# Second graph layer: every eighth batch of edge tiles by one-hot products instead of gathers

### What is the reference?

```python
x = layernorm(x + L0(x, w1, w2, a, src, dst))      # attention over the edges
x = layernorm(x + L1(x, edge_weight, edges))       # the second layer, below

def L1(features, edge_weights, edges):
    msgs = features[src] * edge_weights[:, None]
    enhanced = segment_sum(msgs, tgt)              # one row of sums per node
    counts = maximum(segment_sum(edge_weights, tgt), 1e-8)
    enhanced = enhanced / counts[:, None]
    mask = (counts > 1e-8)[:, None]
    return features * (1 - 0.3 * mask) + enhanced * (0.3 * mask)
```

### What was edited?

In the second layer the rows of the last batch of every eight (50 batches, 200 edge tiles) are not gathered. x1 is kept in SBUF as two parts in the fp32r format, a rounded high part and the remainder. SyncE loads the batch's 512 source numbers into all partitions, ScalarE casts them, and VectorE compares them with the numbers of each of the 49 node tiles ("picks", 128x512, a ring of seven). TensorE multiplies each pick with the node tile's 256 columns (high and low side by side), four products for each node tile, 196 for each such batch, summed in PSUM; ScalarE and VectorE join the halves into the row slots. This work is cut into eight parts, one between the sums of each batch. The weighted one-hots of all steps move from VectorE to ScalarE (square, relu, scale). The node sums have one accumulator in place of an even and an odd one, so each addition waits for the one ahead of it. The loop has one lap less in hardware and four groups more unrolled.

```diff
+    SHARED = E_LAPS * RING * J // (2 * J)
+    FULL_LAPS = E_LAPS - 1
+    PARTS = 2 * J
+    CUTS = [NT * i // PARTS for i in range(PARTS + 1)]
+    OHS = 7
...
+        acc1 = flat_hj[:, 0:NA * W1].rearrange("p (t w) -> p t w", w=W1)
+        x1_parts_r = nc.alloc_sbuf_tensor_at("x1_parts", [P, NT, 2, C], fp32r, offset=acc_at)
+        x1_parts = x1_parts_r[:, :, :, :].bitcast(fp32)
+        picks = nc.alloc_sbuf_tensor_at("picks", [P, OHS, B * P], fp32r, offset=x_at)
+        shared_src = ST[:, :, :].bitcast(i32)
+        shared_id = [weighted[:, :], logits[:, :, :, :].rearrange("p r h k -> p (r h k)")]
...
+        def groups1(engine, one):
+            groups(engine, one, FULL_LAPS)
+            for g in range(FULL_LAPS * RING, NG):
+                one((0, g))
+        def is_shared(G, j):
+            return G[1] % 2 == 1 and j == J - 1 and not (isinstance(G[0], int) and half(G) >= SHARED)
+        def part_of(G, j):
+            odd = G[1] % 2
+            target = half(G) + odd
+            if isinstance(G[0], int) and not 0 <= target < SHARED:
+                return None
+            part = j + (0 if odd else J)
+            return target, G[1] // 2 + odd, range(CUTS[part], CUTS[part + 1])
...
+            def bring_shared(G):
+                if G[1] % 2 == 0:
+                    if isinstance(G[0], int) and half(G) >= SHARED:
+                        return
+                    buf = G[1] // 2 % 2
+                    if not early(G, 4):
+                        sp.wait_ge(id_made, half(G) - 1)
+                    first = half(G) * (2 * J * B) + (2 * J - 1) * B
+                    sp.dma_start(shared_src[:, buf, :].rearrange("p (o k e) -> p o k e", o=1, k=B),
+                                 edge_rows[ds(first, B), 0:P].rearrange("(o k) e -> o k e", o=1).to_broadcast([P, B, P])) \
+                        .then_inc(shared_in[buf], 16)
...
+                        if rnd == 1 and is_shared(G, j):
+                            continue
...
+                    if is_shared(G, j):
+                        pe.wait_ge(share_rows, half(G) + 1)
+                    elif not (isinstance(G[0], int) and number(G) * J + j >= EB):
+                        pe.wait_ge(rows_in[slot(G) // K][j], (lap(G) + (NG // RING + 1)) * (16 * B))
+                    pe.wait_ge(S1_ready, number(G) * J + (j + 1))
...
+                    share(G, j)
+            def share(G, j):
+                if part_of(G, j) is None:
+                    return
+                target, buf, tiles = part_of(G, j)
+                U = psU[buf % 2]
+                for t in tiles:
+                    if t == 0 and not early(G, 3):
+                        pe.wait_ge(share_rows, target - 1)
+                    pe.wait_ge(pick_ready, target * NT + (t + 1))
+                    for e in range(B):
+                        mm = pe.matmul(U[:, e, :], picks[:, t % OHS, e * P:e * P + P],
+                                       x1_parts_r[:, t, :, :].rearrange("p h c -> p (h c)"),
+                                       start=(t == 0 and e % 2 == 0), stop=(t == NT - 1), skip_group_check=True)
+                    mm.then_inc(pick_used, 1)
+            pe.wait_ge(src_turned, len(turn_banks))
+            pe.wait_ge(low_made, CHUNKS)
+            for j in range(J):
+                share((0, -1), j)
...
+            def squares1(G, j):
+                act.wait_ge(local1_ready, number(G) * 2 + 2)
+                if not early(G, RING):
+                    act.wait_ge(sums1_ps, number(G) * (2 * J) + (2 * (j + 1) - 2 * RING * J))
+                for k in range(j * B, j * B + B):
+                    op = act.activation(S[:, slot(G) + k, :], neg_iota[:, :], ACT.Square, scale=-1.0,
+                                        bias=neg_local_g[:, parity(G), k:k + 1])
+                op.then_inc(square1_done, 1)
+            def flags1(G, j):
+                s0 = slot(G) + j * B
+                act.wait_ge(square1_done, number(G) * J + (j + 1))
+                act.activation(S[:, s0:s0 + B, :], S[:, s0:s0 + B, :], ACT.Relu, scale=-1.0, bias=one_col[:, :]).then_inc(relu1_done, 1)
+            def weigh1(G, j):
+                act.wait_ge(relu1_done, number(G) * J + (j + 1))
+                for k in range(j * B, j * B + B):
+                    op = act.activation(S[:, slot(G) + k, :], S[:, slot(G) + k, :], ACT.Copy, scale=weight_g[:, parity(G), k:k + 1])
+                op.then_inc(S1_ready, 1)
+            def make_id(G, target, turn, buf):
+                act.wait_ge(shared_in[buf], (turn + 1) * 16)
+                if not early(G, 2):
+                    act.wait_ge(pick_ready, (target - 1) * NT)
+                act.activation(shared_id[buf], shared_src[:, buf, :], ACT.Copy).then_inc(id_made, 1)
+            def take_shared(G):
+                s0 = slot(G) + (J - 1) * B
+                act.wait_ge(pick_used, half(G) * NT + NT)
+                act.wait_ge(sums1_ps, number(G) * (2 * J))
+                act.activation(rows[:, s0:s0 + B, 0:C], psU[G[1] // 2 % 2][:, :, 0:C], ACT.Copy).then_inc(share_half, 1)
+            def weave1(G):
+                if not early(G, 1) and is_shared(near(G, -1), J - 1):
+                    take_shared(near(G, -1))
+                if G[1] % 2 == 0 and not (isinstance(G[0], int) and half(G) + 1 >= SHARED):
+                    make_id(G, half(G) + 1, G[0] + (G[1] // 2 + 1) // 2, (G[1] // 2 + 1) % 2)
+                for j in range(J):
+                    squares1(G, j)
+                    if not (early(G, 1) and j == 0):
+                        weigh1(*((G, j - 1) if j else (near(G, -1), J - 1)))
+                    flags1(G, j)
...
+                            act.activation(x1_parts_r[:, chunk(c - 1), 0, :], x_sb[:, chunk(c - 1), :], ACT.Copy).then_inc(high_made, 1)
...
-            def onehot1(G, j, i):
-                n = number(G) * (2 * J) + (2 * j + i + 1)
-                if not early(G, RING):
-                    dve.wait_ge(sums1_ps, n - 2 * RING * J)
-                for k in range(j * B + 2 * i, j * B + 2 * i + 2):
-                    op = dve.tensor_scalar(S[:, slot(G) + k, :], neg_iota[:, :], neg_local_g[:, parity(G), k:k + 1],
-                                           weight_g[:, parity(G), k:k + 1], ALU.is_equal, ALU.mult)
-                op.then_inc(S1_ready, 1)
...
+                if not (isinstance(G[0], int) and number(G) < 2):
+                    dve.wait_ge(S1_ready, number(G) * J - J)
                 dve.tensor_copy(neg_local_g[:, parity(G), :], neg_local[:, at]).then_inc(local1_ready, 1)
                 dve.tensor_copy(weight_g[:, parity(G), :], weight[:, at]).then_inc(local1_ready, 1)
+            def low(c):
+                dve.wait_ge(high_made, c + 1)
...
+            def low(c):
+                dve.wait_ge(high_made, c + 1)
+                dve.tensor_tensor(x1_parts_r[:, chunk(c), 1, :], x_sb[:, chunk(c), :], x1_parts[:, chunk(c), 0, :], ALU.subtract) \
+                    .then_inc(low_made, 1)
+            def pick(G, target, buf, t):
+                if t == 0:
+                    dve.wait_ge(id_made, target + 1)
+                if not (early(G, 0) and t < OHS):
+                    dve.wait_ge(pick_used, target * NT + (t + 1 - OHS))
+                dve.tensor_scalar(picks[:, t % OHS, :], shared_id[buf % 2], node_id[:, t:t + 1], None, ALU.is_equal).then_inc(pick_ready, 1)
+            def take_shared(G):
+                m = half(G)
+                s0 = slot(G) + (J - 1) * B
+                U = psU[G[1] // 2 % 2]
+                dve.wait_ge(share_half, m + 1)
+                dve.tensor_tensor(rows[:, s0:s0 + B, 0:C], rows[:, s0:s0 + B, 0:C], U[:, :, C:2 * C], ALU.add).then_inc(share_rows, 1)
+            def add1(G, k):
+                n = number(G)
+                if k % 2 == 0:
+                    dve.wait_ge(sums1_ps, n * (K // 2) + (k // 2 + 1))
+                if not (early(G, 1) and k == 0):
+                    dve.wait_ge(added1, n * K + k)
+                at = acc1[:, ds(tile_of[k], 1), :].rearrange("p o w -> p (o w)")
+                dve.tensor_tensor(at, at, psP[k // 2 % 2][:, k % 2 * 256:k % 2 * 256 + W1], ALU.add).then_inc(added1, 1)
...
             def weave1(G):
 
                 next_idx1(near(G, 3))
                 next_local1(near(G, 1))
                 node_tiles(G)
-                dve.wait_ge(local1_ready, number(G) * 2 + 4)
                 for j in range(J):
-                    for i in range(2):
-                        onehot1(near(G, 1), j, i)
-                        for k in range(j * B + 2 * i, j * B + 2 * i + 2):
-                            add(G, k, W1, sums1_ps, added1)
-            dve.wait_ge(src_turned, len(turn_banks) + 1)
+                    at = (G, j + 1) if j + 1 < J else (near(G, 1), 0)
+                    target, buf, tiles = part_of(*at) or (0, 0, [])
+                    for i in range(B):
+                        add1(G, j * B + i)
```

(127 more changed lines are left out.)

### Where does the old version spend its time?

The page is one execution under the profiler, slowest core; times in us unless marked ns, Lnnn a source line. Parts: engine busy times, 40 slices in busy tenths (PEclk is TensorE's granted clock), DMA queues, the critical chain, the costliest instruction groups (busy, mean ns, idle before and its releaser), DMA issues.

```text
span 4400.7 us, 83185 instructions
## 1 busy us (share of the span) xinstructions
PE 2557.9 (58%) x14510; PEld 2224.3 (51%) x14511; DVE 2655.2 (60%) x8968; ACT 1240.6 (28%) x3322; POOL 3235.5 (74%) x3332
## 2 busy tenths in 40 slices
PE   6877777777777777777734444444444444444443
PEld 5766666666666666666623333333333333333332
DVE  4877777777777777777774444444444444444447
ACT  4655555555555555555520000000000000000001
POOL 6777777777777777777757777777777777777772
PEclk8999999999999999999955555555555555555555
DMA  7222222222222222222212222222222222222221
GB/s 152 65 58 59 58 58 59 58 59 59 58 58 59 59 58 58 59 58 58 58 43 53 53 53 53 53 53 53 53 53 53 53 53 53 53 53 53 53 53 35
DMA packets 204566, 253.14 MB, mean 58 GB/s; under 512 B 103345, under 2 KB 150450, under 8 KB 204258
## 3 DMA queue, kind: packets, MB, share of 16 engines
q0 software_dynamic: 105664, 224.28, 21.8%
q1 hardware_dynamic: 98594, 26.20, 2.8%
HBM read 238.61 MB, written 14.02 MB: 57 GB/s over the span
## 4 chain that ended last, share of the span: by engine, by line
POOL 51%; issue 30%; PE 7%; DVE 5%; DMA 4%; DVEq 1%; ACT 1%; POOLq 1%; SPq 0%; ACTq 0%
POOL rows L456 51%; DMA rows<-x_rows,idx_g 3%; PE psP L685 3%; PE psP L618 2%; DMA rows<-hi_rows,idx_g 1%; PE psU L565 1%; PE psU L569 1%; DVE acc L1036 1%; ACT x_sb L809 1%; DVE rows L1025 0%; DVE weighted L921 0%; DVE x_sb L1168 0%; DVE logits L929 0%; POOLq L453 0%; DVEq L1036 0%
## 5 line engine op out<-in xcount | busy, mean ns | idle before, releaser
L456 POOL DMA_INDIRECT rows<-hi_rows,idx_g x1664 | 1616.1, 971 | 511.3 <-issue 493.8
L456 POOL DMA_INDIRECT rows<-x_rows,idx_g x1612 | 1525.8, 947 | 498.8 <-issue 476.6
L685 PE MATMUL psP<-rows,S 128*128 x3328 | 870.3, 442 | 1239.9 <-DMA rows<-x_rows,idx_g 996.1
L1036 DVE TENSOR_TENSOR acc<-acc,psP 128x136 f32 (+1 forms) x3328 | 911.9, 287 | 1051.6 <-PE psP L685 956.3
L685 PEld LDWEIGHTS psP<-rows,S 128*128 128x128 f32 x3328 | 746.3, 329 | 1363.8 <-issue 1363.4
L565 PE MATMUL psU<-rows,ident 128*128 128x272 f32 x1664 | 495.2, 421 | 391.8 <-DMA rows<-hi_rows,idx_g 369.6
L804 ACT ACTIVATE rstd<-mv,eps_col 128x7 f32<-128x7 f32 x14 | 4.2, 301 | 2115.4 <-DVE mv L1181 2115.4
L618 PE MATMUL psP<-rows,S 128*128 128x136 f32 x3328 | 516.5, 296 | 101.5 <-DVE acc L1036 96.9
L724 ACT ACTIVATE S<-neg_iota,neg_local_g 128x128 f32<-128x128 f32 x1680 | 531.5, 386 | 127.3 <-DVE neg_local_g L898 118.9
L565 PEld LDWEIGHTS psU<-rows,ident 128*128 128x128 f32 x1664 | 292.9, 196 | 501.6 <-DMA rows<-hi_rows,idx_g 302.2
L1211 DVE TENSOR_SCALAR S<-neg_iota,neg_local_g,weight_g 128x128 f32<-128x128 f32 x1680 | 510.8, 349 | 58.2 <-DVE weight_g L1222 51.1
(11 more groups left out here) (159 smaller groups left out, 1555.6 us busy)
## 6 DMA issues: line engine op xcount, KB each, us to landing
rows<-hi_rows,idx_g POOLq DMA_INDIRECT x1664
rows<-x_rows,idx_g POOLq DMA_INDIRECT x1612, 2.5
starts<-starts_flat SPq DMA_DIRECT2D x832, 8.0 KB
starts<-starts_flat SPq DMA_DIRECT2D x832, 0.1 KB
through<-through_flat SPq DMA_DIRECT2D x208, 0.5 KB
hi_rows<-rows SPq DMA_DIRECT2D x12, 272.0 KB, 4.3
x_rows<-x_sb SPq DMA_DIRECT2D x7, 448.0 KB, 3.0
out<-x_sb SPq DMA_DIRECT2D x6, 448.0 KB
```

Source lines behind the costliest of these rows:

```text
L456: pool.indirect_dma_start(rows[:, slot(G) + k, 0:width], None, table, bass.IndirectOffsetOnAxis(ap=idx_g[:, slot(G) // K, k:k + 1], axis=0)) \
L685: mm = pe.matmul(psP[i][:, e * 256:e * 256 + W1], S[:, slot(G) + k, :], rows[:, ds(place_of[k], 1), 0:W1], start=True, stop=True)
L1036: dve.tensor_tensor(at, at, psP[k // 2 % 2][:, k % 2 * 256:k % 2 * 256 + width], ALU.add).then_inc(done, 1)
```

### How fast was the old version?

| what | us |
|---|---|
| time, median of 3 (lowest to highest) | 4397.74 (4397.35 to 4399.31) |
| the profiled execution's own time | 4402.49 |
| its span | 4400.7 |
| POOL busy over the span | 3235.5 (74%) |
| DVE busy | 2655.2 (60%) |
| PE busy | 2557.9 (58%) |
| PEld busy (weight loads, overlap PE) | 2224.3 (51%) |
| ACT busy | 1240.6 (28%) |
| "POOL rows L456" in the chain that ended last | 51% of the span |
| "issue" in the same chain | 30% |

### Faster or slower?

Faster: a run takes 3.8% less time than it did.

The changed kernel takes 4232.74 us (median of 4, 4230.76 to 4233.36) against 4397.55 us (4395.51 to 4399.31) for the kernel before, timed beside it: a ratio of 0.962, 95% interval 0.9608 to 0.9631, so about 165 us faster. The forecast was 4258 us. The profiled execution has a span of 4230.3 us.

The account below looks back on a forecast made before the run. GpSimd's gathers were taken to bound the second layer, with a floor of 35.0 us per eight batches and about 37 expected. 4398 - 150 (50 rounds) + 10 (filling, serial additions) = 4258 us, 8 times in 10 between 4155 and 4520.

Parts of the forecast that it names:

- The gathers set the pace: Second layer: GpSimd's gathers bound it; four fewer in 32 cut eight batches from 40.0 to 35.0 us, up to 250 us.
- A round of eight batches takes 37 us, not 35: Second layer: VectorE and TensorE handing picks through a ring of seven makes rounds about 37 us; 50 rounds save 150 us.
- TensorE fits: Second layer, each round: 196 products take 21 us and sums 7.4, together 29 us, if fp32r is one pass and clock rises.
- The slower side of the forecast: Second layer: two-pass fp32r products make TensorE need 49 us a round, time about 4850 us; slower overall given 0.27.
- VectorE fits with 33 to 35 us: Second layer, each round: 49 picks 22 to 24 us, 32 additions 9, copies and join 2; close to the gathers.
- Filling and serial additions give back 10 us: Second layer: filling the first picks and slower serial additions lose some 10 us of the saving.
- the end hardly changes: After the last gather: the remaining time was expected to hardly change.
- the sum had 140: Whole kernel: the forecast saving, 150 us from 50 rounds less 10 us given back.

### Why was the prediction right, and where its reason was not?

**The gathers set the pace, and 200 fewer of them are worth 250 us.** Right. GpSimd's gathers stay back to back in both kernels. The stretch from the first to the last one shrank by 161.7 us: 250 us of gain by fewer gathers, less 89 us of loss by slower ones.

**A round of eight batches takes 37 us, not 35, because VectorE and TensorE hand picks (the 128x512 compares that select the rows) to each other between the sums.** The size was right (36.7 us) by luck, the reason was wrong, and this is the step that failed. The 89 us that are missing from 250 are the gathers' own: each took 1.012 us in place of 0.947, since GpSimd is held up while VectorE makes 128x512 compares out of SBUF. Of 139 held gathers in 400 us, 95 started while a compare ran and ended 0.81 to 0.83 us after it. With the compares cut to 32 columns, and every TensorE product and the handing over kept, the kernel took 4142.8 us and a round 34.9 us, so the handing over costs nothing that shows. With half of the products left out and the compares kept it took 4233.0 us, no gain at all. With compares of 256 columns reading PSUM and VectorE busy 81% of the time the gathers were 0.946 us and the ratio to the kernel before was 0.9413, that of the 32-column run (0.9414). That is the main cause of the measured outcome: 200 gathers off the path, and about a third of their worth lost to a slower gather.

The Trainium skill, "SBUF — State Buffer", section "Who interferes with whom", says that VectorE and GpSimd share one pair of SBUF ports, that a VectorE operation in a two-port mode (tensor_scalar can enter one) and GpSimd's work shut each other out, whichever comes second waiting, and for the whole instruction. The same page of the Trainium skill, section "A bandwidth-pool intuition that's wrong (but worth ruling out)", has the waiting of a DMA issued by GpSimd end some 115 ns after the VectorE operation does. The trace agrees in part: 41 of 139 long gathers ended 0.11 to 0.13 us after a compare, but 95 ended 0.81 to 0.83 us after the one that ran at their start. It does not bear out the whole instruction: where a gather had one compare wholly inside it and met no other (22 cases), the gather took 0.944 us in the median and the compare 0.481, as they do alone. The Trainium skill, in "Who interferes with whom", also reports tensor_tensor as not stalling such DMAs; here a tensor_tensor compare of 128x256 with both inputs in SBUF left the gathers at 0.997 us. In both points the measurement decides. The Trainium skill, "VectorE: DVE Perf Modes", section "Why PSUM operands drop a tier", says that a PSUM operand rules out the two-port mode; the kernel whose compares read PSUM, with no long gather in 319, agrees.

**TensorE fits: 196 one-hot products at about 0.11 us and the sums, 29 us in a round, if fp32r is one pass and the clock rises.** Right in kind, a little low. A run of 24 products is recorded at 3.07 us and a single one at 0.288, so they follow each other every (3.07 - 0.288) / 23 = 0.121 us, near the estimate for one pass (0.11) and far from that for two (0.213); the granted clock rose from 0.50 to 0.97. TensorE's records are busy 33.2 us of 36.7, and 32.4 of 34.9 with the 32-column picks, so against a round of 35 us it had about 2 us of room left, not 6. The slower side of the forecast, two passes at 0.213 us and 4850 us, did not come about.

**VectorE fits with 33 to 35 us.** Too high: 316 us busy of 400 is 29.0 us in a round. A pick shows 0.50 us in the mean, but two in a row take 0.87 where one takes 0.48, so the second costs 0.39. The forecast had VectorE as an engine that nearly binds. It was not one, and its harm came through the gathers that it held up.

**Filling and serial additions give back 10 us, and the end hardly changes.** Missed by a sign, and the larger part of what the forecast was off by. Gathers begin 1.6 us earlier, the first picks are made while the ring of rows fills, and the part behind the last gather is 7.1 us shorter. Between the profiled executions the kernel saved 170.4 us where the sum had 140: 11.7 us more between the first and the last gather (161.7 against 150), and 18.7 us in these terms (8.7 saved where 10 were to be given back).

### What carries over to other kernels?

Where GpSimd's gathers set the pace, do not only ask whether VectorE has time for the work that replaces some of them; ask which of its operands lie in SBUF and how long each operation is, since here 49 compares of 512 columns to 28 gathers cost 5% on the time from one gather to the next (1.251 to 1.314 us) while VectorE was 79% busy. To tell a bound from a neighbour that is merely busy, take work from each in turn: TensorE at 90% lost a fifth of its busy time here and nothing moved. Look at the distribution of a bounding instruction's durations, not at its median: the median gather moved 3 ns, the mean 65. Then ask what ran when the long ones started, and not only what ran when they should have ended.

### What did the runs show of the hardware?

A gather that starts while VectorE compares out of SBUF can wait for that compare, and then needs 0.81 to 0.83 us more of its usual 0.944. So it comes out longer only when the compare still has over 0.13 us to run (an estimate, 0.944 less 0.816). A compare that starts after the gather and ends before it leaves both as they are: in 22 such cases from 3000 to 3400 us the medians were 0.944 and 0.481 us.

A compare that reads PSUM leaves the gathers alone, even where it is slower: the same 128x256 compare took 0.476 us from PSUM and 0.377 from SBUF, and the kernel with the slower compare had the lower ratio, 0.9413 against 0.9441. It was not tried with all 512 columns, where VectorE may run out of time.

Length counts more than in proportion. Compares of 32 columns held no gather; of 256 columns, 43 of 317 were held and the mean rose by 0.008 us; of 512 columns, 139 of 304 and 0.065 us. Why many gathers that start during a 256-column compare pass unheld was not taken apart.

It works the other way too. Of 527 picks of the changed kernel from 3000 to 3400 us, 112 took over 0.53 us (the median is 0.48), and all 112 ended 0.24 to 0.26 us after a gather that had ended within them. GpSimd's other work also seems to hold up VectorE. At the end of the changed kernel GpSimd joins the two parts of x1 while VectorE still adds:

```profile
4135.43 14.51 POOL L525 TENSOR_TENSOR x_sb<-x_parts 128x896 f32<-128x896 f32 x7
...
4143.93 6.05 DVE L1339 CAST idx_g<-src_idx 128x16 int32<-128x16 int16 x1
...
4149.89 0.16 DVE L1345 CAST neg_local_g<-neg_local 128x16 f32<-128x16 bf16 x1
```

A cast of 16 columns, 0.17 us elsewhere in the median, takes 6.05 us and ends as the last join does (4149.98 and 4149.94), while the additions ahead of it, which run beside earlier joins and read PSUM and SBUF, pass at 0.29 us. The same cast takes 5.84 to 6.00 us at the end of the five runs that change the picks or the products. No run took this apart, so it is read from the traces alone.
